# One core, a two-layer gated cross-attention block: semaphores cleared by ranges, and the second attention's output weights loaded earlier

**Profile.** The page is one execution under the profiler, slowest core; times in us unless marked ns, Lnnn a source line. Parts: engine busy times, 40 slices in busy tenths (PEclk is TensorE's granted clock), DMA queues, the critical chain, the costliest instruction groups (busy, mean ns, idle before and its releaser), DMA issues. The chain is left out here.

```text
span 2942.5 us, 78518 instructions
## 1 busy us (share of the span) xinstructions
PE 2514.6 (85%) x30119; PEld 1676.2 (57%) x30119; DVE 2250.4 (76%) x4695; ACT 2026.3 (69%) x2825; POOL 1587.2 (54%) x984
## 2 busy tenths in 40 slices
PE   6982499999999999999999999848852999999465
PEld 4651377777777777777777777638730233333265
DVE  4764599999899998999999999666664887875365
ACT  3552598989898989889888989517731466667221
POOL 3550577777777777777777777337721000110064
PEclk9995699999999999999999999859975799999688
DMA  5994634223423343334333431121144332220313
GB/s 190 309 292 115 126 82 94 69 72 80 94 69 73 80 95 73 72 76 93 77 72 79 87 79 37 46 61 51 52 127 105 62 63 60 56 53 13 94 41 90
DMA packets 268963, 261.97 MB, mean 89 GB/s; under 512 B 73657, under 2 KB 246297, under 8 KB 268569
## 3 DMA queue, kind: packets, MB, share of 16 engines
q1 hardware_dynamic: 256368, 229.66, 32.1%
q0 software_dynamic: 7168, 14.69, 1.7%
q10 hardware_dynamic: 5056, 12.61, 1.3%
HBM read 184.96 MB, written 71.33 MB: 87 GB/s over the span
## 5 line engine op out<-in xcount | busy, mean ns | idle before, releaser
L1106 POOL TENSOR_TENSOR attention_prob<-attention_prob,attention_side 128x1024 f32<-128x1024 f32 x512 | 1119.4, 2187 | 366.9 <-ACT attention_prob L1199 366.7
L1237 DVE CUSTOM_DVE_ANT_0 attention_prob<-attention_s_ps,attention_away 128x1602 f32<-128x1602 f32 x512 | 934.5, 1825 | 123.0 <-PE attention_s_ps L1149 111.2
L1199 ACT ACTIVATE attention_prob<-attention_prob,attention_lowest 128x1602 f32<-128x1602 f32 x512 | 836.9, 1635 | 140.4 <-DVE attention_lowest L1237 135.1
L1159 PE MATMUL attention_t_ps<-ident,attention_prob 128*128 128x128 f32 (+1 forms) x6656 | 867.7, 278 | 6.9 <-POOL attention_prob L1106 6.9
L1159 PEld LDWEIGHTS attention_t_ps<-ident,attention_prob 128*128 128x128 f32 (+1 forms) x6656 | 716.3, 141 | 204.7 <-issue 183.7
L1210 ACT COPY attention_turned_sb<-attention_t_ps 128x512 f32<-128x512 f32 x1024 | 543.7, 582 | 54.5 <-PE attention_t_ps L1159 41.7
L1252 DVE TENSOR_TENSOR attention_turned_sb<-attention_t_ps,attention_side_t 128x512 f32<-128x512 f32 (+1 forms) x640 | 438.6, 685 | 58.3 <-PE attention_t_ps L1159 58.2
L1173 PE MATMUL attention_o_ps<-attention_turned_sb,attention_values 128*8 128x128 f32 x13312 | 459.5, 273 | 0.0
L1173 PEld LDWEIGHTS attention_o_ps<-attention_turned_sb,attention_values 128*8 128x8 f32 x13312 | 311.6, 89 | 77.1 <-ACT attention_turned_sb L1210 36.9
L801 ACT ACTIVATE attention1late_prob<-attention1late_b_ps 128x1024 f32<-128x1024 f32 (+1 forms) x256 | 262.0, 1024 | 124.2 <-PE attention1late_b_ps L741 119.0
L838 DVE CUSTOM_DVE_ANT_0 attention1late_waste<-attention1late_a_ps,attention1late_away 128x449 bf16<-128x449 f32 x512 | 296.8, 624 | 55.8 <-PE attention1late_a_ps L710 51.8
(11 more groups left out here) (238 smaller groups left out, 2619.5 us busy)
## 6 DMA issues: line engine op xcount, KB each, us to landing
attention_mask<-in_mask SPq DMA_DIRECT2D x32, 800.5 KB, 6.1
k_stack<-context_part SPq DMA_DIRECT2D x48, 400.2 KB, 6.2
attention_side<-in_side SPq DMA_DIRECT2D x32, 512.0 KB, 4.1
v_rows<-context_v_stage SPq DMA_DIRECT2D x16, 832.0 KB, 5.6
attention_values<-v_rows SPq DMA_DIRECT2D x64, 208.0 KB, 3.4
attention_queries<-q_stack SPq DMA_DIRECT2D x64, 192.0 KB, 4.6
context_ctx_t<-in_ctx_t ACTq DMA_DIRECT2D x14, 800.5 KB, 7.6
attention_keys<-k_stack SPq DMA_DIRECT2D x64, 150.2 KB
```

What stands on the lines that cost most here:

```text
L1106: nc.gpsimd.tensor_tensor(prob[:, n % NSLOT, 0:GT * P], prob[:, n % NSLOT, 0:GT * P], side[:, qt], ALU.mult).then_inc(weighted, 1)
L1159: last = nc.tensor.transpose(t_ps[0:m, bank, j * P:(j + 1) * P], prob[:, (step * HG + j) % NSLOT, kt * P:kt * P + m], ident[:])
L1199: nc.scalar.activation(prob[:, n % NSLOT], prob[:, n % NSLOT], ACT.Exp, bias=lowest[:, u:u + 1], scale=-1.0, accum_out=total[:, u:u + 1]). ...
L1237: nc.vector.tensor_tensor_reduce(prob[:, n % NSLOT].rearrange("p (a k) -> p a k", a=2), s_ps[:, :, 0:HALF], away[:, qt].rearrange("p (a k) ...
```

**Old kernel.**

| what | value |
|---|---|
| time, median of 3 runs | 2947.7 us (2943.97 to 2947.89) |
| profiled execution: its own time | 2944.42 us |
| its span in the profile | 2942.5 us |
| mean granted TensorE clock | 0.923 of full speed |
| busy: PE, PEld | 2514.6 us (85%), 1676.2 us (57%) |
| busy: DVE, ACT, POOL | 2250.4 us (76%), 2026.3 us (69%), 1587.2 us (54%) |
| DMA over the span | 261.97 MB, mean 89 GB/s |

**Computes.**

```python
x = x + tanh(g_xattn[0]) * L0_xattn(layernorm(x), ctx, ctx, fside, mask1)   # softmax * fside
x = x + tanh(g_ffn[0])   * L0_ffn(layernorm(x))                             # top 2 of 8 experts
x = x + tanh(g_xattn[1]) * L1_xattn(layernorm(x), ctx, ctx, mask0)          # plain softmax
x = x + tanh(g_ffn[1])   * L1_ffn(layernorm(x))                             # top 1 of 8 experts

def L1_xattn(q, k, v, mask, wq, bq, wk, bk, wv, bv, wo, bo):
    query, key, value = split(q @ wq.T + bq), split(k @ wk.T + bk), split(v @ wv.T + bv)
    scores = where(mask == 0, -1e9, query @ key.T * scale)
    return merge(softmax(scores) @ value) @ wo.T + bo
```

**Modification.**

`clear` sorts the numbers of the phase's semaphores, joins neighbouring numbers to ranges, and clears each range with one instruction. In `late_attention` the loads of `wo` and `bo` are issued right behind the mask's, and TensorE's wait for them moves from the head of its stream to the first projection. VectorE's wait for them ahead of scaling `bo` stays.

```diff
--- before.py
+++ after.py
@@ -92,11 +92,18 @@
 
     def clear(self):
 
+        numbers = sorted(s.num for s in self.semaphores)
+        runs = []
+        for n in numbers:
+            if runs and runs[-1][1] == n:
+                runs[-1][1] = n + 1
+            else:
+                runs.append([n, n + 1])
         with self.nc.Block() as block:
             @block.sync
             def _(sp):
-                for s in self.semaphores:
-                    sp.sem_clear(s)
+                for first, end in runs:
+                    sp.sem_clear(range(first, end))
 
         for s in self.semaphores:
             self.nc.release_semaphore(s)
@@ -599,13 +606,13 @@
                         sp.dma_start(x_old[:, b % 2], x_rows[b * QT:(b + 1) * QT].rearrange("t p d -> p t d")).then_inc(x_in[b % 2], 16)
 
                     sp.dma_start(mask[:], w["mask1"][:, KEY0:].rearrange("(t p) k -> p t k", p=P)).then_inc(mask_in, 16)
+                    sp.dma_start(wo[:], w[f"wo{layer}"]).then_inc(weights_in, 16)
+                    sp.dma_start(bo[:], w[f"bo{layer}"].partition_broadcast(P)).then_inc(weights_in, 16)
                     sp.wait_ge(ones_made, 2)
                     load_keys(0)
                     for r in range(KRING):
                         for par in range(2):
                             sp.dma_start(keys[par * 64 + ROWS:par * 64 + KROWS, r].rearrange("p g k s -> p (g k s)"), one_rows[:]).then_inc(ones_in, 16)
-                    sp.dma_start(wo[:], w[f"wo{layer}"]).then_inc(weights_in, 16)
-                    sp.dma_start(bo[:], w[f"bo{layer}"].partition_broadcast(P)).then_inc(weights_in, 16)
                     load_values(0)
                     load_keys(1)
                     load_values(1)
@@ -674,7 +681,6 @@
             @block.tensor
             def _(pe):
                 with on_path(pe, kept, late):
-                    pe.wait_ge(weights_in, 32)
                     pe.wait_ge(o_cleared, 1)
                     pe.wait_ge(ident_made, 1)
                     pe.wait_ge(far_b_made, 2)
@@ -770,6 +776,8 @@
                         last.then_inc(rows_turned, 1)
 
                     def project(b):
+                        if b == 0:
+                            pe.wait_ge(weights_in, 32)
                         pe.wait_ge(rows_out, b + 1)
                         s = free_slot("project", b)
                         for qt in range(QT):
```

**Outcome.** New time over old: 0.9924, so faster.

The changed kernel takes 2925.34 us (median of 6 runs, 2913.13 to 2929.67) against 2946.68 us before (6 runs, 2943.97 to 2949.67). The ratio is 0.9924, 95% interval 0.991 to 0.9938: 21 us less, about 0.76%. The profiled execution took 2925.22 us, its span is 2922.8 us at a mean granted TensorE clock of 0.924; before it was 2944.42 us, 2942.5 us and 0.923.

What follows compares the result with a forecast made beforehand. The prediction saw two places on the path to the end: clears between phases, where every engine waits for SyncE, and the second attention's start, waiting for bo. 2947.7 - 20.0 - 9.7 = 2918.0 us, expected between 2910 and 2936.

Steps and rivals of the forecast that it cites:

- A clear costs 0.070 us, and its 299 cost 21 us of which 20 go: Between phases, every engine waits for SyncE's clears: 299 at 0.070 us make 21.0 us, none overlapped; 20.0 us go.
- A range costs what one clear costs, and about 1 us is left: In the clears between phases, one or two ranges per phase, each costing one clear, leave about 1 us.
- The fear that it takes the price of a clear for each semaphore in it: Rival at the clears: ranges take 0.070 us or more per semaphore; alone 2938 us, with attention's give-back about 2948 (within 0.2%: 0.05).
- With the weights early, the first scores wait for the first keys, 3.9 us behind the last issue, and come 9.7 us earlier: Second attention's start: scores wait for keys, not bo; 3.85 us after 2264.41 they start at about 2268.3, saving 9.7 us.
- The rest of the second attention keeps its pace, so nothing is given back there: Inside the second attention, units follow one another and later loads move up by two issues, so the 9.7 us stay saved.
- The wait at the first projection costs nothing: TensorE's moved wait in the second attention costs nothing, since the weights landed long before.
- The sum, 2918 us, as if all else stayed: Whole kernel: 2947.7 us less 20.0 for the clears and 9.7 for the second attention's start gives 2918.0 us.

**Why the prediction was right in its mechanism and 7 us too low.**

The main cause of the measured gain, 2946.68 to 2925.34 us, is SyncE's clearing of semaphores between the phases, during which every engine stands still. With one clear for each semaphore the seven gaps sum to 39.3 us in the profile, with ranges to 21.4: 17.9 us. The second cause is the place of `wo` and `bo` in SyncE's queue at the start of the second attention, 10.1 us. Each was run alone, beside the kernel before at 2943.89 us: the ranges alone took 2926.32 us with gaps of 22.1 us, the earlier loads alone 2937.28 us with the first scores 17.6 us after the phase's start instead of 27.4. The second gain is plain in these rows, while in the time of its own run it is only just clear of the noise (ratio 0.998, interval 0.9961 to 0.9999).

The steps of the prediction, one by one:

- *A clear costs 0.070 us, and its 299 cost 21 us of which 20 go.* The mechanism is right, the size a little high: 17.9 us. The price was the slope between two gaps, one with 9 semaphores and one with 41, and the gap with 41 holds more than the clears at their usual pace. Read one by one from the trace, the clears' starts follow each other by 0.058 us (the median in every phase; the rows by phase stand below), but in the phases with 41, 46, 44 and 53 semaphores one step is 0.38 to 0.40 us and a few are 0.08 to 0.11; in the phase with 70 none is. What holds SyncE there is not shown. From the first clear's start to the last one's end the eight phases sum to 18.8 us, with ranges to 0.8, so 18.0 us go, as the gaps say. The term missed by 2 us.
- *A range costs what one clear costs, and about 1 us is left.* Right as far as it matters. There are ten ranges, one or two in a phase, and they sum to the 0.8 us. A range does take longer the more semaphores it holds, 0.040 us for 9 and 0.095 us for 41; that is 0.002 us for each further one (an estimate from these two rows). The fear that it takes the price of a clear for each semaphore in it is refuted.
- *With the weights early, the first scores wait for the first keys, 3.9 us behind the last issue, and come 9.7 us earlier.* Right: the last keys' issue ends at 2256.71 us, the scores start at 2260.56, 3.85 us later, and 10.07 us earlier from the phase's start than before. That the 3.85 us agree so well is in part luck: for `bo` they were counted from the start of its issue, for the keys from the end of theirs.
- *The rest of the second attention keeps its pace, so nothing is given back there.* Right: 451.85 us from the first scores to its end, against 451.53.
- *The wait at the first projection costs nothing.* Right; with that wait put back at the head and the loads left early the kernel took 2918.56 us, and its first scores came 18.25 us after the phase's start and still waited for the keys, so the moved wait itself brings next to nothing.
- *The sum, 2918 us, as if all else stayed.* This is the step that fell short in the first measurement, where the median is 7.3 us above the forecast. In the two profiled executions 10.0 of the forecast 29.7 us are missing: 2.1 in the clears, 6.7 in one stage that the sum left as it was, and 1.6 in all else, while the start of the second attention gave 0.4 more. That stage is the gate stage of the last experts, from the phase's start to its last gate matmul; the change does not touch its instructions, yet it took 44.04 us instead of 37.38. TensorE ran at the lower of its two levels (granted clock 0.50, 1.2 GHz) for the first 33 us of it, before for 17 us. In the lower level one of the stage's eight pieces takes 5.40 us from one to the next (two chained matmuls of 128x512 in 1.89 us, eight small ones in 1.87), in the upper 3.27 us (1.03 and 1.05 us).

The first step and the last one rest on rows of their own. The clears do have rows: the timeline leaves them out, but the view of their source line has them (count, then the shortest, median and longest in ns, then the first and last start in us). Before, the phases with 9, 41 and 70 semaphores:

```profile
L99 SPq EVENT_SEMAPHORE_RANGE_CLEAR  x9: 25/25/35, 15.3 to 15.8; - x9
L99 SPq EVENT_SEMAPHORE_RANGE_CLEAR  x41: 25/30/49, 1895.1 to 1897.8; - x41
L99 SPq EVENT_SEMAPHORE_RANGE_CLEAR  x70: 25/28/30, 2245.5 to 2249.4; - x70
```

After, those with 9 and 41:

```profile
L106 SPq EVENT_SEMAPHORE_RANGE_CLEAR  x1: 40/40/40, 15.8 to 15.8; - x1
L106 SPq EVENT_SEMAPHORE_RANGE_CLEAR  x1: 95/95/95, 1894.2 to 1894.2; - x1
```

So 70 single clears took 3.9 us from the first start to the last, 0.057 us a step, and 41 took 2.7 us, 0.068 us a step.

The timeline of TensorE in the gate stage, the pieces' 128x512 matmuls, first in the changed kernel's first profile, then in its second:

```profile
2728.39 1.89 PE L1946 MATMUL experts_h_ps<-experts_x_t,experts_w_red 128*16 128x512 f32 x2
...
2733.79 1.89 PE L1946 MATMUL experts_h_ps<-experts_x_t,experts_w_red 128*16 128x512 f32 x2
...
2749.99 1.89 PE L1946 MATMUL experts_h_ps<-experts_x_t,experts_w_red 128*16 128x512 f32 x2
...
2754.11 1.03 PE L1946 MATMUL experts_h_ps<-experts_x_t,experts_w_red 128*16 128x512 f32 x2
```

```profile
2727.89 1.89 PE L1946 MATMUL experts_h_ps<-experts_x_t,experts_w_red 128*16 128x512 f32 x2
...
2732.01 1.03 PE L1946 MATMUL experts_h_ps<-experts_x_t,experts_w_red 128*16 128x512 f32 x2
...
2735.28 1.03 PE L1946 MATMUL experts_h_ps<-experts_x_t,experts_w_red 128*16 128x512 f32 x2
```

Five pieces run in the lower level in the first, one in the second. Over the eight profiles of this study the stage's length goes with that number, to within 1.4 us:

| pieces in the lower level | stage, us | kernel |
|---|---|---|
| 1 | 35.32 | changed, second profile |
| 1 | 36.70 | changed, with four more matmuls ahead of the stage |
| 2 | 37.38 | before, first profile |
| 3 | 39.45 | before, second profile |
| 3 | 39.56 | changed, wait at the head |
| 3 | 39.76 | ranges alone |
| 5 | 43.76 | earlier loads alone |
| 5 | 44.04 | changed, first profile |

Both ends of the table are held by the same kernel, and the kernel before stands in the middle. So the 6.7 us are no consequence of the change that these runs could show. In its second measurement the changed kernel took 2916.44 us, ratio 0.9907 (0.9884 to 0.9929), close to the forecast of 2918. That is in part luck: in its profile the gate stage is 2.06 us shorter than before, 35.32 against 37.38, which makes up for the 2.1 us that the clears gave less. How much of the first median's 7.3 us the stage explains is argued from one profiled execution and from the lower granted clock of the longer runs. What is not settled is why the clock rises where it does; making TensorE busy ahead of the stage, tried once, gave a short stage, but no shorter than one without it.

The Trainium skill, TensorE: Matmul & The Clock Gate, section "Part 1: The HAM clock gate", says that the gate has two levels and goes by how busy TensorE has been. The rows agree on the two levels (0.50 and 1.00, with averages between them only where a stretch holds a change). In the seven profiles with the same instructions in the stage the clock rose 12, 17, 22 or 33 us after its start.

The Trainium skill, Perfetto Trace Analysis, section "Sequencer-only Instruction (DRAIN, etc)", says that the profiler reports such an instruction from when its semaphores are satisfied to when its execution ends. The rows of the clears fit: each is 0.025 to 0.049 us long, though the next begins 0.058 us after it began. So adding up the rows' lengths would have given less than half of what the clears cost.

**What to carry to other kernels.**

Between two phases with a common stop, work of one engine's sequencer counts in full, however small its instructions are: look at the gaps in which the timeline has no row on any engine, and then at the rows of the source line that runs there, from the first start to the last end. A slope from two gaps alone can take a single pause for a price. At the start of a phase, order one queue's loads by who needs them first, and look for small loads that hold the first work of two engines behind many large ones. When an untouched stage moves by some microseconds, read the granted clock of that stage in more than one execution before explaining it by the change.

**What the runs showed of the hardware.**

Clears of one semaphore each by SyncE followed each other by 0.058 us, with one longer step of 0.38 to 0.40 us in four of the eight phases; a clear of a range took 0.040 us for 9 semaphores and 0.095 us for 41. TensorE's clock in one and the same stage of one and the same kernel rose after 11.9 us in one execution and after 33.1 us in another, which made 8.7 us of 2920; in the kernel with more matmuls ahead of the stage it rose, fell back after a pause of 2.2 us and rose again 12.3 us after the stage's start. The runs of the changed kernel spread from 2913 to 2930 us, and the mean granted clock of each goes with its time: 0.929 at 2913.13 us, 0.928 at 2918.95, 0.923 to 0.924 at 2925 and above.
